# Placing the transposed probabilities of a windowed attention: one copy engine, or two that share a PSUM bank

### Which function is being tuned?

```python
def local_attention(q, k, v):               # b, 16 heads, 256 tokens, 64
    b, h, n, d = q.shape
    w = WINDOW                               # 32
    nw = n // w
    bq, bk, bv = (t.reshape(b, h, nw, w, d) for t in (q, k, v))
    def look(t):                             # window before, and own window
        p = jnp.pad(t, ((0, 0), (0, 0), (1, 0), (0, 0), (0, 0)))
        return jnp.concatenate([p[:, :, :nw], p[:, :, 1:]], axis=3)
    bk2, bv2 = (look(bk), look(bv))
    sim = jnp.einsum('bhwie,bhwje->bhwij', bq, bk2) * QK_SCALE
    sim = jnp.where(mask, -jnp.finfo(sim.dtype).max, sim)
    attn = jax.nn.softmax(sim, -1)
    out = jnp.einsum('bhwij,bhwje->bhwie', attn, bv2)
    return out.reshape(b, h, n, d)

for i in range(6):
    x = attn_layer(shift_tokens(x), ...) + x
    x = ffn_layer(shift_tokens(x), ...) + x
```

### What does the change do?

The list of copies moves into a function. ScalarE makes the five copies out of the first token tile's partitions (0 to 63) and VectorE the six out of the second's (64 to 127), as the last work of its step; both read the same PSUM bank. TensorE now waits for both engines, by the semaphores `pT_set` and `pT_late`, before it multiplies with the values and before it transposes the next group into the bank.

```diff
--- before.py
+++ after.py
@@ -39,6 +39,21 @@
 LN_EXP = "natural_log_exp_and_others"
 NORM_G = 2.0 ** 10
 NVEC = 9
+
+
+def band_moves(t):
+
+    moves = []
+    for w in range(NW):
+        k0, s0, q0 = (w - 1) * WIN, t * 2 * WIN, w * WIN
+        if w == 0:
+            moves += [(s0 + WIN, WIN, q0, t, 0, 0)] + [(s0, WIN, q0, 0, P - WIN, P)] * t
+        elif k0 % (2 * WIN) == 0:
+            moves.append((s0, 2 * WIN, q0, t, k0, q0))
+        else:
+            moves += [(s0, WIN, q0, t, k0, q0), (s0 + WIN, WIN, q0, t, k0 + WIN, q0)]
+    return moves
+
 
 
 def shape_constants():
@@ -194,7 +209,7 @@
         g_q_mm g_v_mm g_k g_q g_v g_kz g_qz g_s g_mx g_svq g_top g_pv g_mT_mm g_mT g_sT g_p g_o g_oT g_tok g_acc
         g_void_e g_void g_den g_att g_attT_mm g_attT g_y g_res
         split_hi split_lo xh_set xl_set s_qk s_v sq_set v_set ss_set ssm_set ssl_set guess_set nw1_set nw2_set nw3_set rn_set t1_set t2_set add_set qn_set
-        tq_mm tk_mm qT_set kz_set s_mm mx_set sub_set exp_set sum_set inv_set pn_set pt_mm pT_set o_mm o_set
+        tq_mm tk_mm qT_set kz_set s_mm mx_set sub_set exp_set sum_set inv_set pn_set pt_mm pT_set pT_late o_mm o_set
         f_y f_x1 f_xs2 f_mean f_xc f_sq f_var f_ve f_ln f_guess f_n1 f_n2 f_rs f_xr f_xn f_vec f_hg f_hgc f_gate f_h f_y2
         o_t o_add""".split()
         S = {n: ctx.enter_context(nc.semaphore(n)) for n in names}
@@ -659,19 +674,8 @@
                         act.wait_ge(S["pt_mm"], done(i, g, 3))
                         wait(act, "o_mm", done(i, g, 4))
                         src = PS[:, 6, :].rearrange("p (h n) -> p h n", h=HG)
-                        for t in range(TT):
-                            dst = (pT0, pT1)[t]
-                            for w in range(NW):
-                                k0, s0, q0 = (w - 1) * WIN, t * 2 * WIN, w * WIN
-
-                                if w == 0:
-                                    moves = [(s0 + WIN, WIN, dst, 0, 0)] + [(s0, WIN, pT0, P - WIN, P)] * t
-                                elif k0 % (2 * WIN) == 0:
-                                    moves = [(s0, 2 * WIN, dst, k0, q0)]
-                                else:
-                                    moves = [(s0, WIN, dst, k0, q0), (s0 + WIN, WIN, dst, k0 + WIN, q0)]
-                                for r, n, to, d0, c0 in moves:
-                                    last = act.activation(to[d0:d0 + n, :, c0:c0 + WIN], src[r:r + n, :, q0:q0 + WIN], ACT.Copy)
+                        for r, n, q0, to, d0, c0 in band_moves(0):
+                            last = act.activation((pT0, pT1)[to][d0:d0 + n, :, c0:c0 + WIN], src[r:r + n, :, q0:q0 + WIN], ACT.Copy)
                         last.then_inc(S["pT_set"], 1)
 
             sweep_pairs(act, body)
@@ -921,6 +925,15 @@
                                           rmx[:, k, :].unsqueeze(2).to_broadcast([P, TT * HG, 2 * WIN]), ALU.subtract).then_inc(S["sub_set"], 1)
                     if g == 1 and live(i - 2):
                         inverse_deviations(i - 2)
+                    j, gj = unit(i, g, 3)
+                    if live(j):
+
+                        dve.wait_ge(S["pt_mm"], done(i, g, 3))
+                        wait(dve, "o_mm", done(i, g, 4))
+                        src = PS[:, 6, :].rearrange("p (h n) -> p h n", h=HG)
+                        for r, n, q0, to, d0, c0 in band_moves(1):
+                            last = dve.tensor_copy((pT0, pT1)[to][d0:d0 + n, :, c0:c0 + WIN], src[r:r + n, :, q0:q0 + WIN])
+                        last.then_inc(S["pT_late"], 1)
 
             sweep(dve, body)
 
@@ -1115,6 +1128,7 @@
                     if live(j):
 
                         pe.wait_ge(S["pT_set"], done(i, g, 4))
+                        pe.wait_ge(S["pT_late"], done(i, g, 4))
                         if live(i):
                             pe.wait_ge(S["v_set"], done(i, g))
                         wait(pe, "o_set", done(i, g, 5))
@@ -1157,6 +1171,7 @@
                         k = gj % 2
                         pe.wait_ge(S["pn_set"], done(i, g, 3))
                         wait(pe, "pT_set", done(i, g, 4))
+                        wait(pe, "pT_late", done(i, g, 4))
                         for h in range(HG):
                             last = pe.transpose(PS[:, 6, h * P:(h + 1) * P], pr[:, k, h].rearrange("p t k -> p (t k)"), ident[:, :])
                         last.then_inc(S["pt_mm"], 1)
```

### What does the profiler show before the change?

How to read it: one execution, slowest core, us unless ns; L and a number is a source line. 1 busy time by engine, 2 the same in 40 slices (tenths; PEclk the granted TensorE clock), 3 DMA queues, 4 the chain that set the end, 5 groups by cost and what they waited for, 6 DMA issues and landing times. The chain is left out here.

```text
span 2340.5 us, 54506 instructions
## 1 busy us (share of the span) xinstructions
PE 1886.5 (81%) x17058; PEld 1430.5 (61%) x17250; DVE 1851.1 (79%) x3103; ACT 1860.0 (79%) x4786; POOL 1468.5 (63%) x1830
## 2 busy tenths in 40 slices
PE   7999967888878787787878778787877878787776
PEld 2444446666666666666666666666666666666664
DVE  4423346988889898988989898898989889898983
ACT  1433448888988889898888989888898988889894
POOL 3221156776767677677767767676776767677671
PEclk9956888999999999999999999999999999999997
DMA  4000000000001000000000010000000000000000
GB/s 123 1 1 1 28 1 2 1 2 1 0 9 36 0 0 0 0 15 30 0 0 0 9 36 0 0 0 0 10 35 0 0 0 2 13 3 0 0 0 19
DMA packets 29057, 21.97 MB, mean 9 GB/s; under 512 B 14148, under 2 KB 27090, under 8 KB 28114
## 3 DMA queue, kind: packets, MB, share of 16 engines
q1 hardware_dynamic: 29010, 21.35, 3.0%
HBM read 20.29 MB, written 1.05 MB: 9 GB/s over the span
## 5 line engine op out<-in xcount | busy, mean ns | idle before, releaser
L674 ACT ACTIVATE arena<-PS 32x128 f32<-32x128 f32 (+1 forms) x2112 | 569.4, 270 | 190.0 <-PE PS L1161 166.0
L468 POOL TENSOR_TENSOR arena<-arena 128x1024 f32<-128x1024 f32 x192 | 471.6, 2456 | 3.3 <-DVE arena L890 3.3
L438 POOL TENSOR_TENSOR arena<-arena,rinv 128x512 f32<-128x512 f32 x192 | 200.1, 1042 | 423.8 <-DVE rinv L883 419.5
L463 POOL TENSOR_TENSOR arena<-arena,rn 128x512 f32<-128x512 f32 x384 | 412.3, 1095 | 25.4
L1126 PE MATMUL PS<-arena 128*64 128x160 f32 (+1 forms) x3072 | 232.2, 293 | 229.1 <-ACT arena L599 208.6
L875 DVE TENSOR_TENSOR arena<-PS,rot 128x512 f32<-128x512 f32 x384 | 247.2, 685 | 158.0 <-ACT arena L596 156.0
L1126 PEld LDWEIGHTS PS<-arena 128*64 128x64 f32 x3072 | 185.6, 137 | 275.0 <-ACT arena L599 250.5
L1152 PE MATMUL PS<-arena 128*32 128x128 f32 x6144 | 214.0, 281 | 108.2 <-issue 99.6
L890 DVE TENSOR_TENSOR arena<-PS,rot 128x512 f32<-128x512 f32 x384 | 239.9, 667 | 1.2 <-POOL arena L468 1.2
L905 DVE TENSOR_REDUCE ss<-arena 128x16 f32<-128x1024 f32 x192 | 232.0, 1208 | 0.0
L596 ACT ACTIVATE arena<-PS 128x512 f32<-128x512 f32 x384 | 208.9, 595 | 23.8 <-POOL arena L428 10.1
(11 more groups left out here) (153 smaller groups left out, 4670.2 us busy)
## 6 DMA issues: line engine op xcount, KB each, us to landing
w_raw<-in_L_ffn_Wqkv SPq DMA_DIRECT2D x7, 1536.0 KB, 7.2
wo<-in_L_ffn_Wo SPq DMA_DIRECT2D x6, 512.0 KB, 3.7
w<-in_L_ffn_W SPq DMA_DIRECT2D x6, 341.0 KB, 2.8
result<-x_tok SPq DMA_DIRECT2D x4, 256.0 KB, 2.5
x_tok<-in_L_attn_x SPq DMA_DIRECT2D x1, 896.0 KB, 5.5
w<-in_L_ffn_W SPq DMA_DIRECT2D x6, 128.0 KB
arena<-in_c_rot SPq DMA_DIRECT2D x1, 256.0 KB, 10.2
arena<-in_c_mask SPq DMA_DIRECT2D x1, 256.0 KB, 11.4
```

The lines of the kernel that those rows point to most:

```text
L438: pool.tensor_tensor(p2, p2, rinv[:, k, :].unsqueeze(2).to_broadcast([P, TT * HG, 2 * WIN]), ALU.mult).then_inc(S["pn_set"], 1)
L463: pool.tensor_tensor(dst, src, norm.to_broadcast([P, TT, HG, DH]), ALU.mult).then_inc(S["qn_set"], 1)
L468: pool.tensor_tensor(t1[:, k, :], t1[:, k, :], t2, ALU.add).then_inc(S["add_set"], 1)
L674: last = act.activation(to[d0:d0 + n, :, c0:c0 + WIN], src[r:r + n, :, q0:q0 + WIN], ACT.Copy)
```

### What were the times without the change?

| | |
|---|---|
| time, median of 3 runs | 2324.63 us (2312.2 to 2328.04) |
| profiled execution, its own time | 2342.57 us |
| its span | 2340.5 us |
| PE busy | 1886.5 us (81%) |
| DVE busy | 1851.1 us (79%) |
| ACT busy | 1860.0 us (79%) |
| POOL busy | 1468.5 us (63%) |
| copies of L674 on ACT | 2112, 569.4 us busy |

### What was expected?

The prediction took no single engine as the limit before (VectorE and ScalarE 88% busy each) and VectorE alone after. 2324.6 us plus 315 us of copies less 155 us absorbed (+160) gave about 2485 us, range 2430 to 2540.

### Faster or slower?

Slower: a run takes 8.7% more time than it did.

The changed kernel takes 2523.19 us (median of 4 runs, 2512.71 to 2531.83), the kernel before 2319.26 us (4 runs): a ratio of 1.0875, 95% interval 1.081 to 1.0941, or 204 us more. The profiled execution took 2512.71 us.

The account below looks back on a forecast made before the run.

Parts of the forecast that it names:

- VectorE becomes the limit alone, the time grows.: In the loop, VectorE's work would reach 2013 us, above the loop's present 1930 us; slower by over 1% had chance 0.93.
- A copy of 128 columns at 0.27 us, 315 us in all.: Six PSUM copies a step moved to VectorE, estimated at about 270 ns each, add about 315 us over 192 steps.
- 155 us absorbed, as the wait for the squares and the exponentials.: VectorE's waits for ScalarE's squares (0.7 us a step) and exponentials (0.1 us) would end, taking back about 155 us.
- Its work in the loop becomes 1698 + 315.: VectorE's present 1698 us of loop work plus 315 us of copies gives 2013 us.
- The strongest way to the other side, copies of 150 ns,: Rival: VectorE's PSUM copies cost 150 ns, adding 173 us that fill idle time; ends near 2320 us (within 1%: chance 0.04).
- Hindrance in the shared bank: VectorE and ScalarE hinder each other while copying from one PSUM bank; part of the slow case, no separate size given.
- the dear end: Slow case: nothing absorbed in steps where feed-forward work fills VectorE, and both engines hinder each other in one bank.

### Why was the prediction right, and where its terms were off?

**The main cause.** The kernel became slower because the six copies are 337 us of work on VectorE, whose waits in the kernel before could hide only 190 us of work. With VectorE busy 97% of the loop, ScalarE's relief (1860 us busy before, 1590 after) buys next to nothing more: with all eleven copies left on ScalarE and six more on VectorE the span less VectorE's busy time was 315 us, with the relief 300. The runs show VectorE as the limit: with the second tile's copies left out altogether the kernel took 2154 us (ratio to the kernel before 0.918), with three of the six on VectorE and three left out 2322 us (0.987 by the two lower of its four runs), with all six 2523 us (1.0875). Span less VectorE's busy time was 311, 297 and 300 us in these three, against 489 us before.

**"VectorE becomes the limit alone, the time grows."** Right. The prediction gave 2485 us (2430 to 2540); measured were 2523 us, and VectorE was busy 2033 of the loop's 2100 us. The profiled executions differ by only 170 us (2342.57 and 2512.71), because that of the kernel before lay above its other runs and that of the changed kernel was the fastest of its four. The two traces therefore account for 170 us of the 204 us between the medians.

**A copy of 128 columns at 0.27 us, 315 us in all.** Slightly undersized: 292 ns each, 337 us. The prediction had drawn a line through a copy of 256 columns (410 ns) and a subtraction of 512 (692 ns), and the copy of 128 columns lies above it. (By its own product, 6 x 0.27 us x 192, the term is 311 us; the 4 us decide nothing.)

**155 us absorbed, as the wait for the squares and the exponentials.** Undersized: VectorE's idle time fell from 489 to 300 us, by 190 us. The waits before the rotation (the product that needs ScalarE's squares) and before the softmax's row sums (which need its exponentials) gave 173 us (158.0 and 27.2 us became 12.1 and 0.0). The prediction read them from 300 us of the loop, 0.8 us a step; over the whole kernel before they were 185 us, 0.96 us a step. Some 17 us came before the first addition of the feed-forward part (21.9 us became 5.3) and 11 us in the first stage; new gaps before the copies took 19 us back. The reason given was also only half right. The relief does end these waits by itself (181 us off with the second tile's copies left out), but the copies fill them without it: with all eleven copies left on ScalarE and six more on VectorE, VectorE's idle time was 315 us, nearly the same.

**"Its work in the loop becomes 1698 + 315."** This is the step that failed in kind: it took VectorE's other operations as fixed. Some of them, above all those that read two SBUF tiles, stand still while a GpSimd instruction runs, and the change moved them against GpSimd's queue. The product with the layer norm's variance shows it: 46 of its 48 instances started under GpSimd's addition of 1024 columns, ended 0.28 to 0.29 us after it and took 2389 ns on average, against 425 ns where GpSimd was idle. Compared with the kernel before, the two subtractions that form the state's residual took 169 us instead of 76, the two copies of the shifted state 29 instead of 73, and the three operations on the variance 180 instead of 191, for one of them fell from 2262 to 425 ns while the product rose from 1204 to 2389. In sum VectorE's busy time rose by 360 us, the copies' 337 and 23 more. So the traces' sum is 337 + 23 - 190 = 170 us. The errors of the prediction's sum partly cancelled, and that was luck: 45 us too little work, 35 us too little absorbed.

**The strongest way to the other side, copies of 150 ns,** did not come: they took 292 ns. Its price did not fit the prediction's own sum either: 173 us of work less 155 us absorbed is 18 us more, about 2343 us and not 2320; only with the measured 190 us absorbed would it have been free.

**Hindrance in the shared bank,** named as the dear end, did not come either. The copies took 292 ns on average in the changed kernel and 292 ns out of a bank that ScalarE does not read. By their start and end times only 27 of the 1152 ran while ScalarE copied out of the same bank at all, and these took 292 ns too. So the runs say little of what steady overlap would cost. The other half of that dear end, nothing absorbed in some steps, did not come as a loss: more was absorbed than forecast.

**The new wait of TensorE for VectorE's copies,** which the prediction did not price, looks dear in the profile (250 us before the product with the values) and costs nothing that the runs show. TensorE had idled 229 us before that product in the kernel before too, for a copy by ScalarE. With VectorE's copies placed before the maximum over the scores, earlier in its step, this idle time fell to 5 us, and the kernel took 2456 us (1.055; span 2453.7 us), with VectorE 2125 us busy. With the copies left last and GpSimd's addition cut into halves TensorE still waited 243 us for them, and the kernel took 2471 us (1.065; span 2458.6 us), with 2159 us busy. With six copies that the product does not need, and no such wait, it took 2468 us (1.059), with 2138 us busy instead of the changed kernel's 2211.

**What the earlier placing saved,** 86 us of VectorE's busy time, lies almost wholly in the three operations on the variance: 95 us instead of 180. In the two kernels in which the copies stand ahead of these three in VectorE's queue, the first of them starts under GpSimd's addition and takes 1127 or 1318 ns, and the other two find GpSimd idle (425 ns each). In the changed kernel, with the copies behind them, the first meets GpSimd's two products (929 ns) and the second the addition (2389 ns).

What stays open: a kernel that moves the copies in that one step alone was not run, and what sets how the two queues fall against each other elsewhere, as for the residual, is not known. The third of the changed kernel's loss that goes with the placing was measured, and not computed from the rows before.

### What carries over to other kernels?

When two engines take turns at 88% each, work moved from one to the other is free only up to the receiver's idle time in that stage: compare count x duration on the receiver (here 337 us) with that idle time (here 232 us in the loop, and 190 us filled in all) before moving it all; the giver's relief ends when the receiver is full. After a change, subtract the busiest engine's busy time from the span in every variant: if the rest is constant and that engine is busy nearly all of the loop, it sets the time, and long waits of the others, such as TensorE's 250 us, need cost nothing. And look at the mean durations of untouched instructions: an operation of VectorE with two SBUF inputs can cost 0.43 or 2.4 us, according to what GpSimd runs when it starts. Where several such operations follow each other, their place in the queue decides how many of them wait (here 95 or 180 us for the same three).

### What did the runs show of the hardware beyond the forecast?

- A VectorE operation of 256 columns with two SBUF inputs took 425 ns with GpSimd idle and about 2.4 us when it started under GpSimd's addition of 1024 columns (2.45 us); it ended 0.28 to 0.29 us after GpSimd's instruction, in 46 of 48 iterations. Cutting that addition in two let VectorE in between the halves (1351 ns), and the next such operation then waited for the second half (1333 ns).
- VectorE's single-input operation of 256 columns from SBUF (the shifted state) is concerned too: 816 ns on average in the kernel before, where 45 of 48 started under GpSimd's addition and ended 0.14 to 0.15 us after it, and 310 ns in the changed one, where 45 of 48 started with GpSimd idle.
- A VectorE copy of 128 columns from PSUM took 292 ns, with 32 or 64 partitions alike (291 and 294 ns). The Trainium skill, page "VectorE: DVE Perf Modes", section "The TRN2 errata — SBUF-src ops pay a fixed extra latency per instruction", gives 120 cycles plus one per column at 0.96 GHz for PSUM sources; for a copy that is an estimate of 258 ns from the page's figure, 34 ns less than the trace shows, and the trace decides.
- TensorE's granted clock in the loop fell from 0.99 to 0.95 of the 2.4 GHz level, while its busy share fell from 80% (1541 of 1930 us) to 77% (1618 of 2100 us). TensorE did not set the end in the changed kernel, so this cost nothing that the runs show.
